# Attention scores in two pairs of adjacent PSUM banks, one exponential per pair, in a vision-transformer kernel

### What does this kernel compute?

```python
tokens = concat([cls, patches @ W_map.T + b_map]) + positions
mean = jnp.mean(tokens, axis=(-2, -1)); var = jnp.var(tokens, axis=(-2, -1))   # one per image
x = (tokens - mean) / jnp.sqrt(var + LN_EPS) * ln_w + ln_b
q, k, v = per_head(x)
att = softmax(einsum('bshd,bthd->bhst', q, k) / sqrt(16))      # 197 x 197 for each of 12 heads
h = tokens + einsum('bhst,bthd->bshd', att, v)
h = h + attention2(_layernorm(h))                               # again 12 heads of 16
h = h + _layernorm(ffn(_layernorm(h)))
```

### What does the change do?

The five work banks used to be separate tensors, and the scores went round a ring of three of them (2, 3, 4). Now banks 1 to 4 form two tensors of two adjacent banks: pair 0 takes the two score steps of rows 0 to 127 of a quad, pair 1 the two of rows 128 to 196. ScalarE does one exponential of 2 x 394 = 788 columns for each pair, two in a quad in place of four. In a core only bank 0 is left for other work. The order in a quad is now two scores, maxima, two scores, maxima, values, maxima, in place of score, maxima, score, maxima, two scores, maxima, values. The sum for the mean moves from score step 2 to 6 of the second core, that for the variance from 7 to 13, and VectorE's parts of them from maxima steps 8, 9, 10 and 12 to 12, 13, 14 and 17. The two halves of the feed-forward output are issued at steps 1 and 6, and the first transposed rows at step 18 in place of 16.

```diff
@@ -72,16 +72,16 @@
 
 
 
-JOBS = [("down_0", "c3", 0), ("down_1", "c3", 1), ("ot1_0", "c1", 0), ("ot1_1", "c1", 1),
+JOBS = [("down_0", "c3", 0), ("down_1", "c3", 0), ("ot1_0", "c1", 0), ("ot1_1", "c1", 1),
         ("mt2", "c2", 2), ("ot1_2", "c1", 0),
-        ("emb_0", "e", 3), ("emb_1", "e", 4), ("xt2_0", "c1", 2), ("xt2_1", "c1", 1),
-        ("g2_0", "c1", 0), ("g2_1", "c1", 1), ("g2_2", "c1", 0), ("mean", "e", 1), ("var", "e", 1),
+        ("emb_0", "e", 3), ("emb_1", "e", 4), ("xt2_0", "c1", 1), ("xt2_1", "c1", 2),
+        ("g2_0", "c1", 0), ("g2_1", "c1", 3), ("g2_2", "c1", 0), ("mean", "e", 0), ("var", "e", 0),
         ("ot2_0", "c2", 0), ("ot2_1", "c2", 1), ("mt1", "a", 2), ("ot2_2", "c2", 0),
-        ("v1_0", "a", 3), ("v1_1", "a", 4), ("xt1_0", "e", 2), ("xt1_1", "e", 1),
-        ("at_0", "c2", 3), ("at_1", "c2", 4), ("g1_0", "e", 0), ("proj_0", "c2", 2), ("proj_1", "c2", 3),
-        ("g1_1", "e", 1), ("g1_2", "e", 4), ("v2_0", "c1", 0), ("v2_1", "c1", 2),
-        ("ft_0", "c2", 3), ("ft_1", "c2", 4), ("up", "c2", 1)]
-ORDER = ["scores", "maxima", "scores", "maxima", "scores", "scores", "maxima", "values"]
+        ("v1_0", "a", 3), ("v1_1", "a", 4), ("xt1_0", "e", 1), ("xt1_1", "e", 2),
+        ("at_0", "c2", 3), ("at_1", "c2", 4), ("g1_0", "e", 0), ("proj_0", "c2", 1), ("proj_1", "c2", 2),
+        ("g1_1", "e", 3), ("g1_2", "e", 4), ("v2_0", "c1", 0), ("v2_1", "c1", 1),
+        ("ft_0", "c2", 2), ("ft_1", "c2", 3), ("up", "c2", 0)]
+ORDER = ["scores", "scores", "maxima", "scores", "scores", "maxima", "values", "maxima"]
 AHEAD = QUADS
 
 
@@ -91,8 +91,7 @@
 FIRST_FOURS = HG // 4
 assert STEPS == AHEAD + 3 * QUADS
 NBANK = 5
-RING = [2, 3, 4]
-assert STEPS % len(RING) == 0
+PAIRS = [(1, 2), (3, 4)]
 FIRST = 3
 
 
@@ -128,11 +127,11 @@
         k = next(bank for other, _, bank in JOBS if other == name)
         return k, self.before[k]
 
-    def rings(self, s):
+    def rings(self, s, pair):
 
         stop = [other for other, _, _ in JOBS].index(f"ot{s + 1}_0")
-        return [self.before[bank] + sum(self.has(unit) for _, unit, k in JOBS[:stop] if k == bank)
-                for bank in RING]
+        return [(bank, self.before[bank] + sum(self.has(unit) for _, unit, k in JOBS[:stop] if k == bank))
+                for bank in PAIRS[pair]]
 
     def after(self, times=1):
 
@@ -253,8 +252,8 @@
         res = sb("res", [P, NT, D])
 
         mx_bank = [bank("mx_bank0"), bank("mx_bank1")]
-        work = [bank(f"work{k}") for k in range(NBANK)]
-        sc_bank = [work[k] for k in RING]
+        sc_bank = [ctx.enter_context(nc.psum_tensor(f"sc_bank{k}", [P, 2, 512], F32)) for k in range(2)]
+        work = [bank("work0")] + [sc_bank[k][:, half, :] for k in range(2) for half in range(2)]
         av_bank = bank("av_bank")
 
 
@@ -504,17 +503,15 @@
                     if above(QUADS * number + q - 1):
 
                         act.wait_ge(av_full, QUADS * number + q - 1)
-                    for j in range(4):
-                        hp, T = j // 2, j % 2
-                        step = 4 * q + j
-                        act.wait_ge(sc_full, STEPS * number + step + 1)
+                    for T, R in enumerate(ROWS):
+                        act.wait_ge(sc_full, STEPS * number + 4 * q + 2 * T + 2)
                         nc.scalar.activation(
-                            probs[0:ROWS[T], q % 2, T, 2 * hp:2 * hp + 2, :],
-                            sc_bank[step % len(RING)][0:ROWS[T], 0:2 * S].rearrange("p (h s) -> p h s", h=2),
+                            probs[0:R, q % 2, T, :, :].rearrange("p (k h) s -> p k h s", k=2),
+                            sc_bank[T][0:R, :, 0:2 * S].rearrange("p k (h s) -> p k h s", h=2),
                             ACT.Exp, scale=float(DH) ** -0.5).then_inc(exp_done, 1)
-                        if j == 0 and q in (3, 5):
+                        if T == 0 and q in (3, 5):
                             evacuate_values((q - 3) // IMGS)
-                        between(step)
+                        between(2 * q + T)
                 evacuate_values(FOURS - 1)
 
             def high_parts(B, s, u, groups):
@@ -564,18 +561,18 @@
             def body(B):
                 i = B.i
 
-                def beside_1(step):
-                    if B.c3 and step in (2, 3):
-                        ffn_output(B, step - 2)
-
-                def beside_2(step):
-                    if B.c1 and step == 2:
+                def beside_1(pair):
+                    if B.c3 and pair in (1, 3):
+                        ffn_output(B, pair // 2)
+
+                def beside_2(pair):
+                    if B.c1 and pair == 1:
                         high_parts(B, 1, i, (2,))
 
                 if B.c1:
                     exponentials(B.cores, beside_1)
                 elif B.c3:
-                    beside_1(2)
+                    beside_1(1)
                     beside_1(3)
                 if B.c3:
                     if above(IMGS * (i - 2)):
@@ -590,7 +587,7 @@
                 if B.c2:
                     exponentials(B.cores + int(B.c1), beside_2)
                 elif B.c1:
-                    beside_2(2)
+                    beside_2(1)
                 if B.a:
                     max_rows(B, 0, i + 1)
                     values(B, 0)
@@ -726,7 +723,7 @@
             def embedded_images(B, step):
 
                 i = B.i
-                if step == 8:
+                if step == 12:
                     k, count = B.job("mean")
                     dve.wait_ge(full[k], count)
                     nc.vector.tensor_copy(mean_img[:], work[k][:, 0:IMGS])
@@ -734,15 +731,15 @@
                                             work[k][:, 0:IMGS].unsqueeze(1).broadcast_to((P, 2, IMGS)),
                                             ALU.subtract).then_inc(read[k], 1)
 
-                if step == 9:
+                if step == 13:
                     k, count = B.job("mean")
                     dve.wait_ge(read[k], count)
                     nc.vector.tensor_tensor(sq_img[:], dev_img[:], dev_img[:], ALU.mult).then_inc(sq_done, 1)
-                if step == 10:
+                if step == 14:
                     dve.wait_ge(sq_done, i + 3)
                     nc.vector.tensor_tensor(e_img[:], sq_img[:], mv_img[:, :, :, 1],
                                             ALU.add).then_inc(e_done, 1)
-                if step == 12:
+                if step == 17:
                     k, count = B.job("var")
                     dve.wait_ge(full[k], count)
                     nc.vector.tensor_scalar(var_img[:], work[k][:, 0:IMGS], LN_EPS, None,
@@ -918,25 +915,31 @@
             def scores_of(scores, step):
 
                 s, u, number, rings = scores
-                b, h0, T = step_of(step)
+                q, j = divmod(step, 4)
+                four, b = divmod(q, IMGS)
+                T, half = divmod(j, 2)
                 if step == 0:
                     pe.wait_ge(mrows_in[s], 16 * (u + 1))
-                if step < len(RING) and above(rings[step]):
-                    pe.wait_ge(read[RING[step]], rings[step])
-                if above(STEPS * number + step + 1 - len(RING)):
-                    pe.wait_ge(exp_done, STEPS * number + step + 1 - len(RING))
+                if q == 0 and half == 0:
+                    for k, count in rings(T):
+                        if above(count):
+                            pe.wait_ge(read[k], count)
+                pairs = 2 * QUADS * number + 2 * q + T
+                if half == 0 and above(pairs - 1):
+                    pe.wait_ge(exp_done, pairs - 1)
                 for h in (0, 1):
+                    head = 4 * four + 2 * half + h
                     last = nc.tensor.matmul(
-                        sc_bank[step % len(RING)][0:ROWS[T], h * S:(h + 1) * S],
-                        part(stack_k[s], KM, h0 + h, b, COLS[T]),
-                        part(stack_q[s], KM, h0 + h, b, slice(0, S)), start=True, stop=True)
+                        sc_bank[T][0:ROWS[T], half, h * S:(h + 1) * S],
+                        part(stack_k[s], KM, head, b, COLS[T]),
+                        part(stack_q[s], KM, head, b, slice(0, S)), start=True, stop=True)
                 last.then_inc(sc_full, 1)
 
             def times_values(scores, q):
 
                 s, u, number, rings = scores
                 four, b = divmod(q, IMGS)
-                pe.wait_ge(exp_done, STEPS * number + 4 * (q + 1))
+                pe.wait_ge(exp_done, 2 * QUADS * number + 2 * (q + 1))
                 if b == 0 and above(FOURS * number + four):
                     pe.wait_ge(av_read, FOURS * number + four)
                 for T in range(2):
@@ -1039,7 +1042,7 @@
 
                 def beside(step):
                     between(step)
-                    if scores is not None and step == 16:
+                    if scores is not None and step == 18:
                         attention_rows(B, s, 0, scores[2])
 
```

(13 more changed lines are left out.)

### What does the profiler show before the change?

The page is one execution under the profiler, slowest core; times in us unless marked ns, Lnnn a source line. Parts: engine busy times, 40 slices in busy tenths (PEclk is TensorE's granted clock), DMA queues, the critical chain, the costliest instruction groups (busy, mean ns, idle before and its releaser), DMA issues.

```text
span 4493.1 us, 118697 instructions
## 1 busy us (share of the span) xinstructions
PE 4190.8 (93%) x37256; PEld 3036.1 (68%) x37256; DVE 2858.2 (64%) x8798; ACT 2498.7 (56%) x6081; POOL 2116.8 (47%) x2759
## 2 busy tenths in 40 slices
PE   6999999999999999999999999999999999999986
PEld 4666676667667666666766676676676666667663
DVE  3666666666666666666666666666666666666662
ACT  1455655555555555555555555555555565555554
POOL 3445444444544454454454444445444544544432
PEclk8999999999999999999999999999999999999997
DMA  4344454454445445445444544454454454444431
GB/s 97 77 78 78 79 75 78 74 76 82 74 72 84 76 66 86 80 65 82 74 76 77 75 79 74 74 84 74 70 85 77 65 84 76 71 80 75 77 53 26
DMA packets 384896, 337.45 MB, mean 75 GB/s; under 512 B 51792, under 2 KB 376528, under 8 KB 376528
## 3 DMA queue, kind: packets, MB, share of 16 engines
q1 hardware_dynamic: 384848, 336.83, 45.5%
HBM read 81.23 MB, written 19.37 MB: 22 GB/s over the span
## 4 chain that ended last, share of the span: by engine, by line
PE 73%; DVE 9%; ACT 8%; issue 7%; POOL 3%; SPq 1%; DVEq 0%; DMA 0%; ACTq 0%; POOLq 0%
PE av_bank L944 13%; PE work L1030 11%; PE work L929 10%; PE mx_bank L893 10%; PE work L988 7%; PE work L999 6%; PE work L955 5%; PE work L975 4%; ACT probs L511 3%; DVE maxes L653 3%; PE work L1010 2%; ACT xn L553 2%; PE work L1130 2%; PE work L1018 2%; POOL rstd L400 1%
## 5 line engine op out<-in xcount | busy, mean ns | idle before, releaser
L653 DVE TENSOR_REDUCE maxes<-mx_bank 128x2 f32<-128x394 f32 (+1 forms) x3072 | 1641.3, 560 | 969.6 <-PE mx_bank L893 955.4
L511 ACT ACTIVATE probs<-work 128x394 f32<-128x394 f32 (+1 forms) x3072 | 1349.6, 501 | 711.6 <-PE work L929 709.4
L893 PE MATMUL mx_bank<-stack_k,stack_q 96*128 96x197 bf16 (+1 forms) x6144 | 1065.7, 262 | 68.0 <-DVE maxes L653 39.5
L929 PE MATMUL work<-stack_q,stack_k 99*128 99x197 bf16 (+1 forms) x6144 | 1005.2, 261 | 41.4 <-ACT probs L511 32.7
L383 POOL TENSOR_TENSOR parts<-rest,ones 128x394 bf16<-128x394 f32 x384 | 323.5, 842 | 1220.3 <-DVE rest L696 1220.1
L893 PEld LDWEIGHTS mx_bank<-stack_k,stack_q 96*128 96x128 bf16 (+1 forms) x6144 | 568.8, 110 | 319.4 <-DVE maxes L653 183.0
L929 PEld LDWEIGHTS work<-stack_q,stack_k 99*128 99x128 bf16 (+1 forms) x6144 | 546.4, 109 | 342.5 <-ACT probs L511 195.6
L944 PE MATMUL av_bank<-probs,val 128*32 128x197 f32 x12288 | 738.9, 367 | 9.6 <-ACT probs L511 1.3
L1030 PE MATMUL work<-const,xin 128*128 128x192 f32 (+1 forms) x3072 | 546.0, 328 | 0.7 <-DVE down_b L643 0.7
L944 PEld LDWEIGHTS av_bank<-probs,val 128*32 128x32 f32 x12288 | 342.5, 117 | 240.6 <-ACT probs L511 78.1
L1030 PEld LDWEIGHTS work<-const,xin 128*128 128x128 f32 (+1 forms) x3072 | 457.7, 167 | 28.0 <-DVE down_b L643 1.2
(11 more groups left out here) (120 smaller groups left out, 5943.0 us busy)
## 6 DMA issues: line engine op xcount, KB each, us to landing
xin<-x_dram SPq DMA_DIRECT2D x64, 1182.0 KB, 5.2
stack_q<-parts SPq DMA_DIRECT2D x768, 98.5 KB, 3.6
stack_k<-parts SPq DMA_DIRECT2D x768, 98.5 KB, 4.9
stack_q<-parts SPq DMA_DIRECT2D x768, 49.2 KB, 4.4
stack_k<-parts SPq DMA_DIRECT2D x768, 49.2 KB, 2.4
out_dram<-res SPq DMA_DIRECT2D x64, 192.0 KB
out_dram<-res SPq DMA_DIRECT2D x64, 103.5 KB
const<-const_dram SPq DMA_DIRECT2D x1, 3683.0 KB, 12.0
```

Of the source, the lines that this page charges most:

```text
L511: nc.scalar.activation(probs[0:ROWS[T], q % 2, T, 2 * hp:2 * hp + 2, :], sc_bank[step % len(RING)][0:ROWS[T], 0:2 * S].rearrange("p (h s) ...
L653: nc.vector.tensor_reduce(maxes[0:ROWS[T], 2 * b + T, h:h + 2], mx_bank[step % 2][0:ROWS[T], 0:2 * S].rearrange("p (h s) -> p h s", h=2), ...
L893: last = nc.tensor.matmul(mx_bank[step % 2][0:ROWS[T], h * S:(h + 1) * S], part(stack_q[s], KS, h0 + h, b, COLS[T]), part(stack_k[s], KS, ...
L929: last = nc.tensor.matmul(sc_bank[step % len(RING)][0:ROWS[T], h * S:(h + 1) * S], part(stack_k[s], KM, h0 + h, b, COLS[T]), part(stack_q[ ...
```

### What were the times without the change?

| what | value |
|---|---|
| median time of three runs | 4499.99 us |
| time of the profiled execution | 4494.87 us |
| its span in the profile | 4493.1 us |
| mean granted TensorE clock | 0.943 |
| TensorE busy (matmul) | 4190.8 us, 93% |
| VectorE busy | 2858.2 us, 64% |
| ScalarE busy | 2498.7 us, 56% |
| GpSimd busy | 2116.8 us, 47% |
| exponentials (L511), 3072 of them | 1349.6 us, 501 ns each |
| maxima reductions (L653), 3072 of them | 1641.3 us, 560 ns each |

### Did it help?

New time over old: 1.0044, so close to no change.

The changed kernel took 4519.97 us (median of 5 runs, 4514.61 to 4526.3) against 4499.99 us before (4499.27 to 4500.64). The ratio is 1.0044, 95% interval 1.003 to 1.0059: slower by 0.44%, where 4280 us had been forecast.

The account below looks back on a forecast made before the run. TensorE was taken to bound both cores. Gains of 3.4 + 0.4 + 1.8 - 1.75 = 3.85 us a pass, 62 passes, gave 4260 us; with a few passes still losing clock, 4280 us, range 4180 to 4520 us.

Parts of the forecast that it names:

- The variance sum's wait of 1.36 us brings the clock to 1.2 GHz, and costs 3.4 us a pass: Second core, before the change: TensorE waits 1.36 us for `e_img`, then some 6.8 us of half-speed work cost 3.4 us a pass.
- What is left of the wait, 0.95 us, no longer brings the clock down, which gives back 3.4 us: Second core, variance sum: the wait shrinks by 0.4 us to 0.95 us and likeliest leaves the clock up, 3.4 us gained.
- the sum of waits: TensorE's waits in the cores: 0.95 us left before the variance sum, plus the copy's delay; none given for the mean sum.
- The copy comes after the longer exponential, and costs 0.6 us in each of three quads, 1.75 us a pass: Four quads with copy `attT`: each takes 2.85 us, 0.6 us more; one hides it behind the variance wait, 1.75 us lost.
- The other eight quads gain 0.22 us each: Eight quads without the copy: paired banks and spread maxima save 0.22 us each, 1.8 us a pass.
- The sum: Whole pass: 3.4 + 0.4 + 1.8 - 1.75 = 3.85 us gained, 240 us over 62 passes.
- my other terms (3.4, 0.4 and 1.8 us): Gains a pass: 3.4 us from the clock, 0.4 us from the shorter variance wait, 1.8 us from quads without the copy.
- The way to the other side: Waits of 0.8 to 0.95 us drop the clock in both cores, 4690 us; only at the variance sum, 4480 us.

### Why was the prediction wrong?

The main cause of the measured outcome: the change made new waits of TensorE by its own parts, and they spent what it had won, and a little more. (A pass has two cores, the stretches of attention 1 and attention 2, of six quads each; a pass at full clock is one without any time at 1.2 GHz.) TensorE now stands 1.02 us in each pass before the sum for the mean, which has to share one bank with a group that VectorE reads late, behind four maxima reductions, and 1.56 us in three waits for the copy of the finished products. Time at 1.2 GHz fell from 6.83 to 3.8 us a pass, and yet passes grew from 68.27 to 68.67 us on average. With both waits taken away again, the mean sum three steps later and the copy ahead of the exponential, the kernel took 4228.4 us instead of 4520.0 us.

- **"The variance sum's wait of 1.36 us brings the clock to 1.2 GHz, and costs 3.4 us a pass": right in the cause, too large in the size.** With the two image sums moved to the later steps and nothing else changed, the wait and every stretch at 1.2 GHz in the 30 passes measured were gone, and the kernel took 4255.0 us against 4499.3 us; a pass fell from 68.27 to 64.20 us. Of these 4.07 us about 1.2 us were the wait and about 2.9 us the clock; a quad wholly at the lower level had taken 3.90 us and took 2.26 us.
- **"What is left of the wait, 0.95 us, no longer brings the clock down, which gives back 3.4 us": wrong as a step.** The wait that was left was only 0.63 us in a pass at full clock, and no stretch at 1.2 GHz began with it. But the clock still fell in 17 of 28 passes, and cost 1.84 us a pass on average (68.67 less 66.83). The first stretch began 0.3 to 1.1 us after the start of the mean sum, behind a wait that I had not seen; in 8 passes the variance sum then waited 1.16 to 1.32 us, and a second stretch followed there. With the mean sum's wait alone removed, no pass had any.
- **The failed step: the sum of waits put the mean sum at nothing.** I costed only the scores, the variance sum and the copy. But in the cores only bank 0 is left for other work, and the mean sum has to wait for VectorE to read the third group of the second attention out of that bank, 1.02 us in each pass. Moving the mean sum three steps later saved 1.28 us a pass at full clock, and 178 us in all with the clock. In the old order, with the same sum at the same step 6 but in a bank of its own, it waited for nothing. This was visible in the diff: two jobs in a row in one bank, with a late reader between.
- **"The copy comes after the longer exponential, and costs 0.6 us in each of three quads, 1.75 us a pass": right in size.** Waits of 0.61, 0.35 and 0.60 us stood in the trace, the fourth was hidden behind the variance sum, and putting the copy first saved 1.78 us a pass at full clock. The quad 3 took 2.81 us, where I had said 2.85 us. The exponential took 0.83 us and not the 0.7 us I had estimated, but the copy began 0.72 us after its start. The values alone waited less at the end of the first core (0.35 us), but quad 5 with the tail of the core lost 0.70 us.
- **"The other eight quads gain 0.22 us each": nearly right in the first core, too large in the second.** They gained 0.14 to 0.28 us in the first. In the second, with the mean sum moved out of its wait, the first three quads took 7.53 us together, against 7.99 us in the old order with the sums moved: 0.46 us less and not 0.66 us, with the first quad 0.33 us longer. The fifth took 2.81 us against 2.70 us, a loss. So with both waits gone the kernel is only 26.5 us faster than with the old order and the sums moved (4228.4 against 4255.0 us).
- **The sum.** I had a pass at 68.27 - 3.85 = 64.4 us. It measured 68.67 us. The 4.3 us between are 1.84 us of clock and 2.4 us at full clock. Of these, 1.28 us are the mean sum. The other 1.1 us are left when both waits are gone: by my other terms (3.4, 0.4 and 1.8 us) such a pass takes 62.67 us, and it measured 63.81 us. About 0.5 us of that is the clock's cost taken too high, an estimate. The rest, the quads that gained less and the short new waits (0.2 us each, three in a pass) against a variance wait 0.3 us shorter than forecast, no run separates.
- **The way to the other side.** I had the clock falling in both cores, with 4690 us, or only at the variance sum, with 4480 us. Neither came: in the 28 passes it fell in the second core alone, and first at the mean sum; the waits of 0.61 and 0.35 us in the first core brought no stretch. That 4520 us lies just inside the range (to 4520 us) is luck: the range had room for a clock that fell as before, not for a new wait beside it.

All of this is measured, but for one thing. Why the same wait of 1.02 us is followed by the lower clock in one pass and not in the next was only seen, not tried. With the copy's waits gone it happened in 6 of 30 passes instead of 17 of 28, although none of those waits stands within 11 us of the mean sum; what differs is the length of a pass (65.05 us against 66.83 us at full clock). The Trainium skill, "TensorE: Matmul & The Clock Gate", section "Part 1: The HAM clock gate (the "warmup" mystery)", says that the hardware's measuring runs freely and does not start anew with the kernel. By that rule one and the same wait can count or not, by when it falls; the trace agrees (17 of 28 passes, and a spread of 11.7 us over the runs against 1.4 us before, where every pass was alike), but no run here varied the phase alone, so this cause is not shown.

### What carries over to other kernels?

When a change takes buffers away, list for each remaining one its users in order and who reads it last: two jobs in a row in one bank with a late reader between make a wait that no busy share shows. When an instruction is made longer, look at what stands behind it in the same queue; here a copy of 0.48 us that another engine needed was worth 1.8 us a pass by its place alone. And try the parts of a combined change one by one: the sums moved alone gave 244 us, which the rest of the change used up.

### What did the hardware show?

- A wait of TensorE of only 1.36 us among dense work was followed by 6.83 us at 1.2 GHz, in every one of 28 passes; one of 1.02 us was followed by time at 1.2 GHz in 17 of 28, and where the longest waits were 0.63 us, in none of 30.
- What time at 1.2 GHz costs depends on what it meets. A quad wholly at that level took 3.90 us against 2.26 us, so 0.42 of its time was lost. 3.41 us at that level made a pass 1.55 us longer. In passes with 6.83 and 10.24 us, where the wait before the variance sum grew too, it was 3.5 and 5.1 us.
- Behind a stretch at 1.2 GHz a later wait was longer in some passes: the variance sum waited 0.63 us in a pass at full clock, and 1.16 to 1.32 us in 8 of the 17 passes in which the clock had fallen before it. In these 8 a second stretch followed.
- One exponential of 788 columns over two adjacent banks took 826 ns on average against two of 501 ns, and back to back two of them took 1.54 us. The Trainium skill, "ScalarE: Activation LUTs", section "What ACT_TABLE_LOAD costs", gives 186 ns + 0.833 ns a column for an immediate scale and bias, and an overlap of about 93 ns back to back. By it I estimate 842 ns for 788 columns, and 1.59 us for two; the trace lies 2% and 3% below. The exponentials took 93 us less of ScalarE (1349.6 to 1256.7 us), but it stood idle 711 us waiting for scores, as before (709 us); no run shows time gained by them alone.
